# Two transfers a slot instead of three for the shifted factors, a solve order regrouped at the ends of its groups, and extra products on zeros

## The edit

The shift. The weights' columns are put in another order, so that each feature's partner stands on the next partition: 127 rows go in one transfer, and the last row in a second one. The sign of the wrapped columns is turned for 33 columns instead of 2.

The order. The products with `w_beta` (the strengths) go from slot 4 to slot 12 of group 0. `couple_halves` of a group is issued in two pieces of 12 in slots 14 and 15 of the next group, instead of three of 8. After the last slot, VectorE works `query_sums`, `group_scales`, `decayed_gram`, `to_lanes` and `solve_rows(1, 3)` of the last group before `couple_halves(1)`, and TensorE and ScalarE are reordered to match.

The extra products. 4, 6 and 4 products of a block of ones with zeros are put into the first three slots, and 10 into slot 3 of the second group; nothing reads them. (`spare_products(n)` was there: n matmuls of 128x128 by 128x512 bf16 into one bank.)

The loads. `w1` and `w3` wait for the last `outputs` instead of for the last product and the last `solve_all`.

```diff
 # SyncE, per slot k
-                    load(dst[HD:2 * HD, :], src[0:HD, :], name)
-                    load(dst[0:HD - 1, :], src[1:HD, :], name)
-                    load(dst[HD - 1:HD, :], src[2 * HD - 2:2 * HD - 1, :], name)
-                sp.wait_ge(S["feat_done"], SLOTS)
+                    load(dst[0:127, :], src[1:128, :], name)
+                    load(dst[127:128, :], src[32:33, :], name)
+                sp.wait_ge(S["o_ps"], 2 * NT)
                 load(w1, A["w1"], "in_ffn2")
-                sp.wait_ge(S["e_ps"], NT)
                 load(w3, A["w3"], "in_ffn2")
 # TensorE, slots
+                if k < 3:
+                    spare_products((4, 6, 4)[k])
+                if g == 1 and i == 3:
+                    spare_products(10)
...
-                if g == 0 and i == 4:
+                if g == 0 and i == 12:
                     pe.wait_ge(S["xT_done"], 3)
...
-                if g == 1 and i >= 13:
-                    couple_halves(0, 8 * (i - 13), 8 * (i - 13) + 8)
-                if g == 2 and i >= 14:
-                    couple_halves(1, 8 * (i - 14), 8 * (i - 14) + 8)
+                if g and i >= 14:
+                    couple_halves(g - 1, 12 * (i - 14), 12 * (i - 14) + 12)
             query_sums(2, 1)
-            couple_halves(1, 16, 24)
             gram(2, NH - 1)
+            query_sums_T(2, 1)
+            couple_rows(1, 0, 8)
             outputs_T(2)
-            couple_rows(1, 0, 8)
-            query_sums_T(2, 1)
             couple_rows(1, 8, 16)
 # ScalarE
-            wrapped = w_heads[:, :, 2 * HD - 2:2 * HD]
+            wrapped = w_heads[:, :, 32:65]
...
+            copy_pairs(1)
             copy_sums(2, 1)
-            copy_pairs(1)
 # VectorE
-                dve.wait_ge(S[f"turned{k % RING}"], 48 * (k // RING + 1))
+                dve.wait_ge(S[f"turned{k % RING}"], 32 * (k // RING + 1))
...
-                    if g and i == 0:
-                        query_sums(g - 1, 1)
                     if i == 10:
                         query_sums(g, 0)
                     product(g * 2 * NH + i)
-                    if g and i == 0:
+                    if g and i == 1:
+                        query_sums(g - 1, 1)
                         group_scales(g - 1)
...
-            couple_halves(1)
             query_sums(2, 1)
             group_scales(2)
             decayed_gram(2)
             to_lanes(2)
-            solve_rows(1, 5)
+            solve_rows(1, 3)
+            couple_halves(1)
             scaled_values(2, 0)
             scaled_values(2, 1)
+            solve_rows(3, 5)
+            add_projected(2)
             solve_rows(5, 8)
-            add_projected(2)
             causal_scores(2)
+            norm_affine(2)
             solve_rows(8, 10)
-            norm_affine(2)
+            last_norm(2)
             solve_rows(10, 12)
-            last_norm(2)
             outputs(3)
 # host: order of the weights' columns
-    turns = np.concatenate([q, np.roll(q, -2)])
+    turns = np.concatenate([q[0::2], q[:1], q[1::2], q[1:]])
```

## The computation

```python
def _dpfp(x):
    x = jnp.concatenate([relu(x), relu(-x)], axis=-1)                       # 128 values
    x = jnp.concatenate([x * jnp.roll(x, i, axis=-1) for i in (1, 2)], -1)  # 256 features
    return x / x.sum(-1, keepdims=True)
...
beta = sigmoid(beta); q = _dpfp(q); k = _dpfp(k)
denominator = einsum('lbhd,lbhd->lbh', cumsum(k, axis=0), q)
def step(W, inp):
    qt, kt, vt, bt = inp
    delta = bt * (vt - einsum('bhd,bhde->bhe', kt, W))
    W = W + einsum('bhd,bhe->bhde', kt, delta)
    return W, einsum('bhd,bhde->bhe', qt, W)
out = SCALE * out / (denominator + EPS)
x = h + out @ W_o.T        # then a layer norm
```

## The kernel as it stood

| what | before |
|---|---|
| median of 3 runs (lowest, highest) | 553.3 us (546.86, 554.02) |
| profiled execution: own time, span | 547.23 us, 545.4 us |
| TensorE matmul busy | 464.2 us (85%) |
| VectorE busy | 361.9 us (66%) |
| ScalarE busy | 210.7 us (39%) |
| 250 to 260 us: PE busy, granted clock, DMA share | 8.05 of 10 us, 0.79, 0.64 |
| 300 to 320 us: PE busy, VectorE busy | 12.77 of 20 us, 19.11 of 20 us |
| 380 to 410 us: PE busy, VectorE busy, granted clock | 20.18 of 30 us, 21.20 of 30 us, 0.67 |

### Profiler output for the unedited kernel

One profiled execution on the slowest core, in us unless ns is written; L12 is line 12 of the kernel. 1 busy time (PEld: TensorE's weight loads), 2 busy tenths in 40 slices (PEclk: granted clock), 3 DMA queues, 4 the chain that ended last, 5 costly groups with the idle time before them and its releaser, 6 DMA issues.

```text
span 545.4 us, 14347 instructions
## 1 busy us (share of the span) xinstructions
PE 464.2 (85%) x5907; PEld 320.7 (59%) x5907; DVE 361.9 (66%) x880; ACT 210.7 (39%) x441; POOL 59.9 (11%) x88
## 2 busy tenths in 40 slices
PE   7989779789979889898978679786578799999996
PEld 3555444347922229695634345564267676799995
DVE  0469997799759997556338958992682547224574
ACT  1136812336585425415444434341033452334410
POOL 0010021104106000020000000010002210100012
PEclk9999998989988999998789889898768989999998
DMA  8999000000020000006666654544000440000001
GB/s 256 429 415 209 2 1 2 0 1 1 2 79 1 0 1 2 1 1 168 164 176 166 183 164 126 141 120 157 2 4 5 158 154 1 1 1 1 2 1 43
DMA packets 14624, 45.56 MB, mean 84 GB/s; under 512 B 3600, under 2 KB 6288, under 8 KB 13664
## 3 DMA queue, kind: packets, MB, share of 16 engines
q1 hardware_dynamic: 14560, 44.65, 26.4%
HBM read 25.17 MB, written 0.59 MB: 47 GB/s over the span
## 4 chain that ended last, share of the span: by engine, by line
PE 48%; DVE 30%; issue 10%; ACT 5%; DMA 2%; SPq 2%; POOL 1%; DVEq 1%; ACTq 0%; POOLq 0%
PE ps L658 6%; PE ps L1086 5%; PE ps L643 5%; PE ps L683 4%; PE ps L788 4%; DVE regA L1925 3%; PE ps L1098 3%; DVE regA L1905 2%; PE ps L1051 2%; DMA regA<-in_patches 2%; SPq L320 2%; PE ps L805 2%; DVE HA L1537 2%; DVE lower L1991 2%; PE ps L950 2%
## 5 line engine op out<-in xcount | busy, mean ns | idle before, releaser
L1925 DVE TENSOR_TENSOR regA<-regW 128x768 f32<-128x768 f32 x48 | 45.5, 955 | 18.6 <-DMA regW<-regW 17.9
L788 PE MATMUL ps<-regW 128*128 128x384 f32 x96 | 45.4, 581 | 2.1 <-DVE hscs L1941 1.3
L1905 DVE COPY_PREDICATED regA<-ball,ps 128x768 f32<-128x768 int32 x45 | 40.6, 1002 | 4.5 <-ACT ball L1259 4.5
L1285 ACT ACTIVATE regW<-ps 128x384 f32<-128x384 f32 x48 | 23.6, 492 | 50.6 <-PE ps L788 34.9
L805 PEld LDWEIGHTS ps<-regA 128*32 128x32 f32 x1152 | 19.0, 117 | 26.1 <-DVE regA L1925 20.0
L2149 DVE TENSOR_TENSOR regA<-ps,regA 128x512 f32<-128x512 f32 x16 | 11.1, 692 | 34.2 <-ACT regA L1422 34.2
L1495 POOL TENSOR_TENSOR rstd<-rstd,mhalf 128x1 f32<-128x1 f32 x36 | 21.1, 585 | 111.2 <-DVE rstd L1837 90.7
L805 PE MATMUL ps<-regA 128*32 128x65 f32 x1152 | 23.1, 233 | 11.9 <-DVE regA L1925 11.8
L723 PE MATMUL ps<-ohs,regA 128*128 128x384 bf16 x96 | 25.9, 354 | 7.7 <-DVE regA L1905 1.4
L683 PE MATMUL ps<-ball,regW 128*128 x256 | 30.8, 280 | 1.0 <-DVE ball L1910 0.6
L1228 ACT ACTIVATE ball<-ps 128x128 f32 x80 | 22.2, 278 | 24.5 <-PE ps L683 15.9
(11 more groups left out here) (322 smaller groups left out, 940.1 us busy)
## 6 DMA issues: line engine op xcount, KB each, us to landing
regW<-regW SPq DMA_DIRECT2D x48, 192.0 KB
regW<-regW SPq DMA_DIRECT2D x48, 189.0 KB
regW<-in_w SPq DMA_DIRECT2D x3, 2048.0 KB, 8.7
regW<-in_wd SPq DMA_DIRECT2D x1, 4096.0 KB, 18.8
regW<-in_wu SPq DMA_DIRECT2D x1, 4096.0 KB, 29.0
regA<-in_tab SPq DMA_DIRECT2D x2, 1024.0 KB, 18.5
regA<-in_patches SPq DMA_DIRECT2D x1, 1296.0 KB, 10.0
regW<-in_qkw SPq DMA_DIRECT2D x1, 1024.0 KB, 5.2
```

Source lines behind the costliest of these rows:

```text
L788: post(nc.tensor.matmul(unit_at(n, 0, 384), w_heads[:, i % 2 * NH + i // 2, :], xT[:, a * 128:b * 128], start=True, stop=True), "unit_ps")
L1285: nc.scalar.activation(h[:, 0:384], unit_at(n, 0, 384), ACT.Relu).then_inc(S["relu_done"], 1)
L1905: post(nc.vector.copy_predicated(dst, m.unsqueeze(1).to_broadcast([128, 2, 384]), src), "tab_used")
L1925: post(nc.vector.tensor_tensor(featT[:, r % 6, :, :, 0 if side else 33:32 if side else 65], a, b, ALU.mult), "feat_done")
```

## Timing with the edit

Slower: a run takes 110.5% more time than it did.

| what | before | after |
|---|---|---|
| median (lowest, highest) | 551.93 us (546.86, 554.02) | 1161.85 us (1153.87, 1163.38) |
| runs | 4 | 4 |
| ratio to before, 95% interval | | 2.105 [2.087, 2.123] |
| profiled execution's span | 545.4 us | 1158.6 us |

The account below looks back on a forecast made before the run. The prediction took SyncE's issue of transfers to pace the first group, and VectorE and TensorE the second and third. It summed 8 + 5 + 1 - 2 = 12 us faster, to 541 us, range 530 to 551.

Parts of the forecast that it names:

- The extra products: 24 added products, about 0.2 to 0.4 us each, some in idle time, some on the path: 2 us lost.
- The step that failed: First group's slots: SyncE issues three transfers in 1.9 us; without one a slot needs about 1.3 us of issue.
- The rival that was named: All 48 slots: one transfer of 127 rows lands later, about 0.25 us longer each, 566 us; slower had chance 0.06.
- one issue fewer: First group: dropping one of a slot's three transfers saves 0.6 us for each of 13 slots, 8 us.
- The end of the solve: After the last slot: 5.7 us of last-group work moves into VectorE's 13.9 us wait, about 5 us off the end.
- the later weight loads: TensorE's 3.7 us gap at 375 us, while first expert weights load: loading later takes perhaps 1 us off.
- the second and third groups: Slots of these groups: VectorE and TensorE carry the chain, so no gain was counted.

## Looking back

### Why the prediction was wrong

The forecast was 541 us, 2% faster; the kernel took 1161.85 us, 2.1 times the time before.

**The main cause.** The copy that shifts each slot's factors along the partitions was made of transfers of 64, 63 and 1 rows and became 127 and 1. In these runs a transfer was dealt out in equal shares, to the largest number of DMA engines, up to 16, that divides its number of rows. 127 is a prime, so 381 of a slot's 384 KB went through one of sixteen DMA engines, a row of 3072 B every 0.122 us: 15.48 us a slot, 48 slots one after the other, 727.5 us where it had been 116.5 us. That is 611 of the 613 us that the profiled span grew by. With those 127 rows cut into 64 and 63 again and all else of the change kept, the kernel took 542.62 us; with 126 and 1 rows 544.02 us; with 124 and 3 rows, where 4 is the largest divisor, 613.7 us at 4.09 us a slot, most slices of the slots at 101 to 104 GB/s in place of 26. The Trainium skill states the same in "DMA: Bandwidth & Descriptors", section "Why a DMA increments its semaphore by 16 and not by 1": the largest number up to 16 that divides both sides' slowest dimension is used, with 127 partitions on a single engine as its example. The traces agree with it: the counts of small packets of all five shapes (3600, 2448, 2736, 4608 and 2400) come out of it, two of them forecast before their runs.

**The step that failed.** In the trace before, SyncE spent 1.9 us to issue a slot's three transfers, and the forecast went on: "Without one of them a slot needs about 1.3 us of issue." It took a transfer's price for the time that SyncE spends to issue it, and put the moving of the bytes at nothing, whatever the shape. Moving them took 15.48 us a slot. The bytes were the same, 384 KB a slot; the number of engines was not. The trace of the kernel before had the price of one engine: in the first group's slots the DMA share was 0.63 at 171 GB/s, which is about ten busy engines at 17 GB/s each, and by that 381 KB on one engine are an estimated 23 us. No row of the kernel before shows on how many engines 127 rows would go.

**The rival that was named.** The forecast gave as its strongest way to a slower kernel that one transfer of 127 rows lands later than 64 and 63 did, and priced it at 0.25 us a slot, 566 us in all (12 us and 2 us for the extra products, on 553.3 us, make 567 us). It named the right transfer, but not why it should land later, and the price was worked out from no row: it was 15.48 - 2.48 = 13.0 us a slot, some fifty times as much.

**What was right, but drowned.** The forecast took SyncE's issue as the first group's pace and 8 us as the worth of one issue fewer. With two transfers of 64 rows each, which sixteen engines share, the kernel took 537.02 us against 542.62 us with transfers of 64, 63 and 1 rows and all else alike: 5.6 us, with intervals of the two ratios to before that overlap. In the profiles the first group took 26.5 us against 31.3 us, 4.8 us. So the direction was right, and the term was too large by about half.

**The end of the solve.** Moving 5.7 us of VectorE's work into its wait of 13.9 us was forecast to bring 5 us, and the later weight loads 1 us. With transfers of 64, 63 and 1 rows and the rest of the change that wait was 1.8 us, and from the last product to the end of the span it took 168.7 us where it had taken 176.1 us, 7.4 us less. But the second and third groups, where the forecast counted nothing, took 87.5 us where they had taken 81.1 us, 6.5 us more. From the second group's first product to the end it was 257.15 us before and 256.25 us after, 0.9 us less, and 1.0 us less with two transfers of 64 rows. These are single profiled executions, and runs of one kernel lie up to 7 us apart; as far as they show it, the work that was moved filled the wait, and nearly all that it gained was lost ahead of it. What the loads, the order and the 10 extra products of the second group each did wasn't tried apart.

**The extra products.** They were forecast to cost 2 us. In the first group, with transfers of 64, 63 and 1 rows, the granted clock was 1.00 where it had been 0.81 before, and the group took 31.3 us where it had taken 35.4 us, 4.1 us that the forecast didn't count; its first product came 1.8 us later (0.2 us with 126 and 1 rows). In the second and third groups the clock was 0.88 where it had been 0.94. The products with `w_beta` moved within the first group, from 257 to 275 us, so part of its gain may be theirs; what the extra products cost or gave by themselves wasn't measured.

**The sum.** With two transfers of 64 rows the kernel took 537.02 us beside 549.62 us for the kernel before on the same chip: 12.6 us less (ratio 0.9762 [0.970, 0.983]), where 12 us were forecast. That agreement is luck, and it is another kernel than the one forecast: the saved issue gave 5 to 6 us of 8, the end and the loads with what they cost ahead about 1 us of 6, and the first group with its three transfers kept gave 4 us that stood nowhere in the sum, all by single profiled executions. The one shape whose price was guessed made the result.

### What to carry to other kernels

Before one transfer replaces several, look at its number of rows: it is spread over the largest number of DMA engines up to 16 that divides it, so 64 + 64 or 126 + 1 are fast here, 124 uses four engines and 127 one. The price of a badly divided transfer is its bytes over the 25 GB/s that each of its engines moved here; work that out first, and only then count the issues saved. If a layout is free, choose it so that every transfer has a multiple of 16 rows: here an order of the weights' columns gave two transfers of 64 and 5.6 us. And judge a new order from the first stretch that it touches to the end, not by the one wait that it was made for: here a wait of 13.9 us fell to 1.8 us, and the time from the second group on by about 1 us.

### What the runs showed of the hardware

An issue is not of fixed length. SyncE's issues of the shifted copies in the kernel before, and then in the kernel after (ns, minimum/median/maximum):

```profile
L320 SPq DMA_DIRECT2D regW<-regW x144: 495/604/1327, 244.6 to 363.3; - x144
```

```profile
L320 SPq DMA_DIRECT2D regW<-regW x96: 618/5682/15166, 245.5 to 965.2; - x96
```

With transfers queued up on one engine, SyncE stood up to 15.2 us in a single issue, as long as one transfer streams. Mostly this was the issue of the single row, 3 KB, right behind the 127 rows; the issue of the 127 rows themselves took 0.62 to 0.74 us in most slots and 4.65 us at most. With the 127 rows cut into 64 and 63 the longest issue was 1.41 us. So here the long issues were the sign of a slow transfer, and not its cause.

One DMA engine moved 25 to 27 GB/s from SBUF to SBUF in rows of 3072 B; four moved 101 to 104 GB/s in most slices of 15 us.

TensorE's clock fell as it waited: from 300 to 960 us it was busy for 132 of 660 us at a granted clock of 0.55, near the lower of its two levels (1.2 and 2.4 GHz). Its feature projections, 96 in both kernels, took 581 ns each before and 737 ns after.
